# Spike layer of a fused recurrent, mixture-of-experts and convolution kernel: blocks of 16 steps, lag 18, and wider TensorE products ahead of the experts

### What does this kernel compute?

```python
x = x + rnn(x)      # h <- tanh(x_t @ Wx.T + h @ Wh.T), returns the state before the step
x = x + spike(x)    # u <- a*(u - s) + (1-a)*(x_t @ W.T + s @ Vz);  s <- (u > 1)
x = x + moe(x)      # 2 shared experts, 8 routed ones of which each token takes the best two
x = x + conv_ssm(x) # 32 taps over time, projections, a linear scan over time, output projection
```

### What was edited?

```diff
-RNN_STEPS, SPIKE_STEPS = 32, 8
+RNN_STEPS, SPIKE_STEPS = 32, 16
 LAG = SPIKE_STEPS + 2
...
-STAGE_AT = [3 * j for j in range(STAGES)]
+STAGE_AT = [7 * j // 2 for j in range(STAGES)]
...
+KEPT_BUSY, BUSY_STEPS, BUSY_COLS = range(24, 37), 8, 192
...
 def steps_at(g):
 
-    return WARM_STEPS if g >= MOE_FROM[0] else 1
+    return WARM_STEPS if g >= MOE_FROM[0] else BUSY_STEPS if g in KEPT_BUSY else 1
...
-        ps_y = view(y_bank, P)
+        ps_y, ps_unread = view(y_bank, P), hid_bank[-1][:, 0:BUSY_COLS]
...
+            def keep_busy():
+
+                products(ps_unread, [(wx_split[0][:, 0, 0:P], wx_split[0][:, 1, 0:BUSY_COLS])])
...
                     spike_step(s)
+                if g in KEPT_BUSY and s % SPIKE_STEPS:
+                    keep_busy()
```

### Where does the old version spend its time?

The page is one execution under the profiler, slowest core; times in us unless marked ns, Lnnn a source line. Parts: engine busy times, 40 slices in busy tenths (PEclk is TensorE's granted clock), DMA queues, the critical chain, the costliest instruction groups (busy, mean ns, idle before and its releaser), DMA issues.

```text
span 364.2 us, 22374 instructions; the slowest of 8 cores (360.3 to 364.2 us)
## 1 busy us (share of the span) xinstructions
PE 337.7 (93%) x8902; PEld 325.6 (89%) x8902; DVE 288.6 (79%) x1668; ACT 256.8 (71%) x1226; POOL 208.0 (57%) x401
## 2 busy tenths in 40 slices
PE   2699899899999999999999999999999898998984
PEld 2588898899999999999999999999999897988874
DVE  3787899487547899875567798988878789899896
ACT  4465888566767688765667787887877777787823
POOL 2745458312641268338833587578544765798753
PEclk9999999999999999999999999999999999999998
DMA  7877433001000200010002000020002000200003
GB/s 191 237 202 192 159 94 110 11 4 63 5 4 4 61 5 4 5 58 9 4 4 62 4 4 4 6 61 5 2 4 63 4 5 4 61 19 14 4 0 118
DMA packets 7560, 17.07 MB, mean 47 GB/s; under 512 B 1824, under 2 KB 4000, under 8 KB 7456
## 3 DMA queue, kind: packets, MB, share of 16 engines
q1 hardware_dynamic: 7376, 15.64, 15.1%
q10 hardware_dynamic: 80, 0.00, 0.0%
HBM read 14.55 MB, written 1.08 MB: 43 GB/s over the span
## 4 chain that ended last, share of the span: by engine, by line
PE 74%; DVE 12%; issue 6%; ACT 4%; POOL 3%; DMA 1%; SPq 0%; DVEq 0%; ACTq 0%; POOLq 0%
PE rnn_bank L610 22%; PE hid_bank L610 20%; PE spike_bank L610 15%; PE y_bank L610 14%; PE hid_bank L722 2%; DVE dve_bank L1051 2%; DVE hid_lo L1171 2%; POOL hid L1291 1%; DMA small<-small_w 1%; ACT h_split L849 1%; DVE w_split L1142 1%; POOL tap_sum L1302 1%; DVE h_split L1074 1%; DVE stream L1080 1%; DVE u_mem L1093 1%
## 5 line engine op out<-in xcount | busy, mean ns | idle before, releaser
L610 PE MATMUL rnn_bank<-h_split,wh_split 128*128 128x40 f16 (+1 forms) x3060 | 125.0, 179 | 8.9 <-ACT h_split L849 2.7
L610 PEld LDWEIGHTS rnn_bank<-h_split,wh_split 128*128 128x128 f16 x3060 | 106.8, 97 | 15.4 <-DVE h_split L1074 4.6
L610 PE MATMUL hid_bank<-stream_split,w_split 128*128 128x128 f16 (+1 forms) x1596 | 112.1, 214 | 0.4 <-issue 0.3
L610 PE MATMUL spike_bank<-spikes,v_split 128*128 128x40 f16 (+1 forms) x2040 | 91.4, 179 | 2.8 <-issue 1.8
L610 PE MATMUL y_bank<-hid_hi,w_split 128*128 128x128 f16 (+1 forms) x864 | 89.6, 213 | 1.6 <-DVE stream L1180 1.2
L849 ACT ACTIVATE h_split<-rnn_bank 128x8 f16<-128x8 f32 x255 | 45.1, 177 | 64.7 <-PE rnn_bank L610 62.5
L610 PEld LDWEIGHTS hid_bank<-stream_split,w_split 128*128 128x128 f16 x1596 | 86.0, 98 | 1.0 <-issue 0.9
L1291 POOL TENSOR_TENSOR hid<-hid,gates_all 128x256 f32<-128x256 f32 (+1 forms) x72 | 59.0, 822 | 41.1 <-ACT hid L883 25.3
L1302 POOL TENSOR_TENSOR tap_sum<-tap_sum,tap_product 128x128 f32<-128x128 f32 (+3 forms) x114 | 65.0, 581 | 22.3 <-ACT tap_product L906 22.1
L610 PE MATMUL y_bank<-hid_lo,w_split 128*128 128x128 f16 (+1 forms) x432 | 73.9, 213 | 0.0
L610 PEld LDWEIGHTS spike_bank<-spikes,v_split 128*128 128x128 f16 x2040 | 70.1, 96 | 4.0 <-issue 2.0
(11 more groups left out here) (158 smaller groups left out, 479.8 us busy)
## 6 DMA issues: line engine op xcount, KB each, us to landing
rows<-big_w SPq DMA_DIRECT2D x14, 512.0 KB, 4.0
gates_all<-gates_scratch SPq DMA_DIRECT2D x7, 512.0 KB, 4.6
small<-small_w SPq DMA_DIRECT2D x1, 772.0 KB, 7.4
stream<-x_t SPq DMA_DIRECT2D x2, 256.0 KB, 4.4
gates_all<-gates_scratch SPq DMA_DIRECT2D x2, 256.0 KB, 3.9
out_t<-stream SPq DMA_DIRECT2D x2, 256.0 KB, 3.1
small<-small_w SPq DMA_DIRECT2D x1, 384.0 KB, 3.4
stream<-x_t SPq DMA_DIRECT2D x1, 384.0 KB, 4.1
```

The costliest lines, as they stand in the source:

```text
L610: last = nc.tensor.matmul(out, w, v, start=first and j == 0, stop=j == len(pairs) - 1, skip_group_check=True)
```

### How long did it take before?

| | us |
|---|---|
| median of 3 runs | 366.71 (366.68 to 368.57) |
| the profiled execution's own time | 365.98 |
| its span on the slowest core, 6 | 364.2 |
| spans of the eight cores | 360.3 to 364.2 |
| TensorE products busy | 337.7 (93% of the span), 8902 products |
| VectorE, ScalarE, GpSimd busy | 288.6, 256.8, 208.0 |

### Faster or slower?

About level: a run takes 0.41% less time than it did.

The changed kernel takes 365.55 us (median of 20 runs) beside 367.81 us of the kernel before on the same chip: a ratio of 0.9959, 95% interval 0.9943 to 0.9975, so 1.5 us less (0.9 to 2.1), within the 0.5% that I called no change. Those two medians are of all runs; a few runs (3 of 20 before, 1 of 20 after) fell in a slower state of the chip and count neither in the ratios nor in the medians given from here on, which are 367.2 before and 365.54 after. The forecast for the median was 366.4, which was 0.3 us under the three runs of before that I had then (366.71). So the level came out within 0.9 us, and the change itself was forecast at -0.3 and measured at -1.5. The profiled execution took 365.21 us with a span of 363.4 us, again on core 6; the eight spans are 361.5 to 363.4 (before: 360.3 to 364.2).

A forecast was written before the change was run, and what follows sets the result against it. Bounds taken: a chain ahead of the experts, VectorE with TensorE in slots 37 to 56, TensorE in the dense stretch, and its clock. Terms summed to -0.3 us, 365.7 in the profiled execution, 366.4 as median; range 363.4 to 369.6.

The forecast's parts named there:

- Eight more slots in front: Everything from the first expert part moves 8 slots back, adding chain slots of 0.82 us: +6.5 us.
- the inputs that now lie there: Recurrent input products of slots 31 and 32 now lie in chain slots and delay the spike sums: +0.9 us.
- wider products: Chain slots: 32 columns instead of 4 end later, 0.02 us for 13 slots; the unread product fits idle time: +0.3 us.
- rival D: Chain slots: the unread product is on the path, +1.6 us over its term, 368.0 us; chance 0.09.
- Blocks of 16: Among the experts, 14 blocks at 0.36 us start instead of 29 at 0.30, saving TensorE input products: -3.5 us.
- The clock at the first experts: Wider slots 24 to 36 raise TensorE's clock, so the first expert slots run at 2.4 GHz: -1.7 us.
- rival B: First experts: the clock stays low or falls again, so -1.7 becomes about 0, 368.1 us; chance 0.09.
- Eight expert slots without a recurrent step: At the end, experts finish 8 slots after the recurrent layer, in cheaper slots: -1.8 us.
- Making of weights: It overlaps experts in 23 slots instead of 28, and later loads cost nothing: -0.6 us.
- GpSimd and VectorE: GpSimd's groups of five double in width, the last 0.4 us later before the last router: +0.2 us.
- rival C: Doubled GpSimd groups collide with routed experts' gates and delay tanhs: +3.5 us, 369.9 us; chance 0.13.
- Rival A: Expert slots: VectorE was the hidden limit, so they speed up further: -1.8 us more, 364.6 us; chance 0.27.

The follow-up runs named there:

- e12: Changed kernel with the unread product cut to 4 columns and the products of slots 24 to 36 back at 4; 367.34 us, 0.9992 of the kernel before.
- e3: Changed kernel with blocks of 8 steps instead of 16, lag still 18; 370.99 us, 1.0109 of the kernel before.
- e4: Changed kernel with the raw weights loaded at the old times, 3 slots apart; 364.45 us, 0.9926 of the kernel before.
- e11: Changed kernel with raw weights loaded every 3 slots and the last columns of x in five small loads; 364.16 us, 0.9924 of the kernel before.
- e10: Kernel before plus eleven unread products of 4 columns in slots 17 to 28, other products not widened; 368.67 us, ratio 1.0050.
- e9: Kernel before with raw weight loads 3.5 slots apart instead of 3, nothing else; 371.67 us, ratio 1.0144.
- e1: Changed kernel without the wider products and without the unread product; 368.74 us, 1.0036 of the kernel before.
- e6: Changed kernel with the unread product of 192 columns, but products of slots 24 to 36 at 4 columns; 366.56 us, 0.9979 of the kernel before.
- e5: Changed kernel without the unread product, products of slots 24 to 36 still 32 columns wide; 367.14 us, 0.9990 of the kernel before.

### Why was the prediction right, and where it was not?

The level came out, 366.4 forecast and 365.55 measured, and the change lay inside the 0.5% as forecast; the change itself, -0.3, was missed by 1.2 us. Most terms were near, one had the wrong sign, one was too small, and an effect of 1 to 2 us was not among them.

- **Eight more slots in front** (+6.5), **the inputs that now lie there** (+0.9), **wider products** (+0.3): +7.7 forecast, +7.03 measured. Without the early clock (e12) it is +7.6; the 0.6 less is the clock, which now helps in slots 29 to 36 too. Wide products cost 0.02 a slot at the low clock, as taken, and rival D is refuted. The reason was not as I had it: the time from the start of the last recurrent product to the tanh is 0.225 us with 32 columns and 0.203 with 4, and the rest of the slot is unchanged. So the width delays one product of the chain by 22 ns, and not two. The Trainium skill (TensorE: Matmul & The Clock Gate, Single matmul latency) has N/1.2 in the latency at the low clock, by which an estimate for 28 columns is 23 ns. The trace's 22 ns agrees; it was my "twice a slot" that made the other estimate +0.6.
- **Blocks of 16** (-3.5): -3.5 in the 177 slots from the 40th expert slot on, 2.8 of it from input products (6.6 us before, 3.8 after) and 0.4 from unexplained idle time that was there before and is gone. With the lag held at 18 (e3) they give 4.0 of 5.5 us in the dense slots, the last ones and those behind them, the three pieces that leave GpSimd included.
- **The clock at the first experts** (-1.7) and **inputs that left them** (-0.6): the first eight expert slots take 2.13 less, beside 2.3 forecast, but for other reasons. With the clock as late as before (e12) they already take 1.6 less: 0.4 of that is unexplained idle time that stood there before; the other 1.2 stand beside 0.6 forecast for the input products, and no run sets them apart. The clock gives 0.5 there and 0.6 in the eight slots ahead, 1.1 in all, and against the same instructions without work the whole kernel gains 1.2 by its runs (0.3 to 2.1). That is at the lower part of the bounds of 0.9 to 2.2. Some of it is lost again: rival B's second half, "or falls again", came true for one stretch each on cores 5, 6 and 7.
- **Eight expert slots without a recurrent step** (-1.8): -2.0, 1.06 a slot instead of 1.31. I had forecast near 1.0.
- **Making of weights** (-0.6): here the prediction failed. "That loads are issued later costs nothing: pieces come 3 slots later, their use 8" looked only at who reads the load. The stretch rose by 0.9 instead, and e4 takes 1.3 back there by the old times alone. What the step left out, as far as the runs show, is that loads share the DMA engines with the instruction blocks of TensorE, which in these slots has hardly any spare time. The trace of before showed such stalls (1.95 us a core), and I had not costed them.
- **GpSimd and VectorE** (+0.2), rival C: TensorE waits for others for 1.2 us in the dense stretch, where C wanted over 3. The +0.3 behind the last slot is all that could be charged to it.
- **Rival A**: slots 37 to 56 take 1.03 each, 1.01 in e4, not 0.9. VectorE is busy for 16.14 of 19.40 us in slots 45 to 64, so it was not the limit that was left.
- A term of **1 to 2 us that no rival had**: where the added products put everything behind them. Twelve unread products moved the time by 1.6 us to the better in the changed kernel and eleven by 1.8 to the worse in the old one. That it is the place of TensorE's instruction blocks relative to the transfers is read from the traces (the idle times at 95 us, the store of the gates) and was not set apart by a run of its own.

So forecast and result agree within 0.9 us partly by luck: the loss of 1.3 us by late loads and the gain of 1.6 us by the place of the added products were both absent from the sum, and nearly cancel.

### What carries over to other kernels?

When a load is moved in time, ask not only who waits for its data but what else crosses the DMA engines and the issuing queue then: here it cost about 1.2 us, by the traces through late instruction blocks, and in the old kernel some 5 us by a store queued behind it. When an edit adds or removes instructions on an engine that is never idle, a twin with the same instructions and no work tells its effect from that of their place; for differences under 2 us it is needed before a mechanism is credited. Keeping TensorE's clock up paid 1.2 us in one kernel and nothing in the other, where TensorE was stopped for 1 to 2 us just after. So look for such stops first; putting the large loads where TensorE waits anyway, or cutting them small, is what e4 and e11 suggest.

### What did the runs show of the hardware?

**TensorE's instructions come in blocks of 16 KB, and a late one goes with a stop.** The page of the changed kernel, by DMA queue (packets, MB, share of 16 engines):

```profile
q1 hardware_dynamic: 7376, 15.64, 15.1%
q8 instruction: 69, 1.13, 1.3%
```

69 blocks carry the 8722 products and as many weight loads, one per 4 to 5 us in the dense slots. In the traces of all fourteen kernels there are some 320 idle times of 0.25 us or more that no semaphore explains, in 30 to 130 us. Each ended 2.2 to 4.0 us (middle 2.4) after the transfer of a block had started. Of the 102 that lasted 0.8 us or more, the block had started 5.5 us (middle) after the one before it, and in the 1.5 us ahead of it loads had kept the 16 DMA engines busy for 65% (middle). The 829 blocks at 30 to 75 us that no such idle time followed had started 4.1 us after the one before, with loads at 28% ahead of them (middle), though 31% of them had over 60% too: such a load makes a late block likelier and not sure. Core 4 of the changed kernel has two in a row:

```profile
63.31 0.45 PE L612 MATMUL rnn_bank<-h_split,wh_split 128*128 128x40 f16 x12 [1.39 <-issue]
...
68.62 0.24 PE L612 MATMUL rnn_bank<-h_split,wh_split 128*128 128x40 f16 x3 [1.61 <-issue]
```

Their blocks started at 60.99 and 66.17, 5.4 and 5.2 us after the ones before, with loads at 71 and 76%. The Trainium skill (Runtime: NRT & Kernel Launch, Instruction fetch mechanics) has such 16 KB blocks of 256 instructions, with a cost that is mostly hidden. The blocks agree with the trace; the cost does not while loads run: single stops of up to 2.1 us, and 1 to 3 us a core in these kernels. That a block's lateness comes from the loads ahead of it is supported by the shares and by e4 and e11; it was not isolated by a kernel without loads.

**A short store beside a block.** The store of the gates, 4 KB, was done after 1.4 us on all eight cores of the kernel before, and after 3.2 to 3.6 us in e10, where a block started 1.0 to 1.5 us after its issue, among its packets; before, the block started at 1.4 us, with the last packet through at 1.0.

**The clock falls back after such a stop.** Outside e9 it fell 26 times before 300 us; 23 of these came within 1.7 us of the end of, or in, an idle time of 0.79 us or more (core 5: idle until 37.98, fall at 39.0; core 6: until 48.56, fall at 49.8; core 7: until 64.73, fall at 65.1). Only 25 of the 102 long ones were followed by a fall, so a stop makes it possible and not sure. The Trainium skill (TensorE: Matmul & The Clock Gate, What's actually happening) states that the low clock is the default and that activity releases it. With less work ahead of the experts the clock rises at 44 to 48 us (e1, e6, e12, and four cores of e5) instead of 32 to 35, which agrees.
